# Reordering the beat of two top-2 expert stages: routing, statistics and gates one beat closer to their use, tokens turned ahead of the mix

### Which function is being tuned?

```python
router_probs = jax.nn.softmax(x @ router_w + router_b, axis=-1)
top_p, top_i = jax.lax.top_k(router_probs, K)             # K = 2 of E = 8
top_p = top_p / jnp.sum(top_p, axis=-1, keepdims=True)
expert_out = jnp.einsum('bnd,edc->bnec', x, expert_w) + expert_b
gathered = jnp.take_along_axis(expert_out, top_i[..., None], axis=2)
return jnp.einsum('bnk,bnkc->bnc', top_p, gathered)
...
t = t + _L1_ffn_ref(_ln_t(t), L1_ffn_router_w, L1_ffn_router_b, L1_ffn_expert_w, L1_ffn_expert_b)
```

### Which lines change?

On VectorE the statistics and norm in beat n are those of beat n+2 instead of n+3, and the route that of n+1 instead of n+2; they stand between the products of the first half. On TensorE the turning of the gates moves from inside the first mix to the start of the beat, and the first half's tokens are turned ahead of the first mix, the second half's after it. On ScalarE `root` moves behind `save_mixed(n, 1)`. In t3 the loads of columns are issued two later. The prologues are shortened to fit. Amounts of work are the same.

```diff
--- before.py
+++ after.py
@@ -1647,20 +1647,18 @@
             keep_gates(0)
             for i in range(2):
                 spread_gates(0, i)
-                if rows is not None:
-                    load_columns(7 + i)
             for n in range(NB):
                 if rows is None and XR <= n + 4 < NB:
                     load(n + 4)
-                if rows is not None and 2 * n + 9 < 2 * NB:
-                    load_columns(2 * n + 9)
+                if rows is not None and 2 * n + 7 < 2 * NB:
+                    load_columns(2 * n + 7)
                 if n > 0:
                     store(n - 1)
                 if n + 1 < NB:
                     keep_gates(n + 1)
                     spread_gates(n + 1, 0)
-                if rows is not None and 2 * n + 10 < 2 * NB:
-                    load_columns(2 * n + 10)
+                if rows is not None and 2 * n + 8 < 2 * NB:
+                    load_columns(2 * n + 8)
                 if n + 1 < NB:
                     spread_gates(n + 1, 1)
             store(NB - 1)
@@ -1757,27 +1755,28 @@
                     dve.tensor_tensor(z[:, i, q, :], z[:, i, q, :], ht[:, m.k % HR, i, :], ALU.mult).then_inc(z_ready, 1)
 
             def beat(n):
-                weigh(n, 0, [0, 1])
-                if n.plus(1).within(NB):
+                stats_due, route_due = n.plus(2).within(NB), n.plus(1).within(NB)
+                if stats_due:
+                    stats(n.plus(2))
+                weigh(n, 0, [0])
+                if route_due:
+                    route(n.plus(1))
+                weigh(n, 0, [1])
+                if stats_due:
+                    norm(n.plus(2))
+                weigh(n, 0, [2])
+                if route_due:
                     gate(n.plus(1))
-                weigh(n, 0, [2, 3])
-                if n.plus(3).within(NB):
-                    stats(n.plus(3))
+                weigh(n, 0, [3])
                 weigh(n, 1, range(4))
-                if n.plus(2).within(NB):
-                    route(n.plus(2))
-                if n.plus(3).within(NB):
-                    norm(n.plus(3))
 
             first = Beat(0, 0, 0)
-            for i in range(2):
-                stats(first.plus(i))
-                norm(first.plus(i))
-            stats(first.plus(2))
+            stats(first)
+            norm(first)
+            stats(first.plus(1))
             route(first)
-            norm(first.plus(2))
+            norm(first.plus(1))
             gate(first)
-            route(first.plus(1))
             over_beats(dve, beat, link, 3 + 11 + 1 + 3)
 
         @block.scalar
@@ -1846,9 +1845,9 @@
                     save_turned(m, 1)
                     for i in range(2):
                         save_logits(m, i)
+                save_mixed(n, 1)
                 if n.plus(3).within(NB):
                     root(n.plus(3))
-                save_mixed(n, 1)
                 finish(n, 0)
                 if due:
                     gap(m)
@@ -1867,9 +1866,9 @@
             root(first)
             prepare(first)
             root(first.plus(1))
-            root(first.plus(2))
             gap(first)
             prepare(first.plus(1), first)
+            root(first.plus(2))
             gap(first.plus(1))
             over_beats(act, beat)
 
@@ -1910,11 +1909,9 @@
                 pe.transpose(pT[0][:, 0:128], gates[:, m.k % 2, :, :].rearrange("p e j -> p (e j)"),
                              ident[:, :]).then_inc(gates_turned, 1)
 
-            def mix(m, i, gates_of=None):
+            def mix(m, i):
                 since(pe, oc_saved, 2 * m.n + i - 1)
                 for q in range(4):
-                    if gates_of and q == 2:
-                        turn_gates(gates_of, 4 * m.n + 7)
                     pe.wait_ge(z_ready, 8 * m.n + 4 * i + q + 1)
                     for s in range(2):
                         ins = pe.matmul(pO[i][64 * s:64 * s + 64, :], ew[:, q, :], z[:, i, q, 512 * s:512 * s + 512],
@@ -1946,10 +1943,13 @@
             def beat(n):
                 m = n.plus(2)
                 due = m.within(NB)
-                mix(n, 0, n.plus(1) if n.plus(1).within(NB) else None)
+                if n.plus(1).within(NB):
+                    turn_gates(n.plus(1), 4 * n.n + 7)
                 if due:
-                    for i in range(2):
-                        turn(m, i)
+                    turn(m, 0)
+                mix(n, 0)
+                if due:
+                    turn(m, 1)
                     route(m)
                 mix(n, 1)
                 for i in range(2):
```

### What did one profiled run look like?

One profiled execution on the slowest core, in us unless ns is written; L12 is line 12 of the kernel. 1 busy time (PEld: TensorE's weight loads), 2 busy tenths in 40 slices (PEclk: granted clock), 3 DMA queues, 4 the chain that ended last, 5 costly groups with the idle time before them and its releaser, 6 DMA issues. The chain is left out here.

```text
span 6677.6 us, 132203 instructions
## 1 busy us (share of the span) xinstructions
PE 5252.8 (79%) x45758; PEld 3438.3 (51%) x45758; DVE 4291.0 (64%) x9710; ACT 3674.1 (55%) x6942; POOL 1268.9 (19%) x1164
## 2 busy tenths in 40 slices
PE   6777777663896888669996999712999999958887
PEld 4555555422453333259996999301555555523332
DVE  6666666687322898772223344778777777758896
ACT  4555555465443777462224322636766677747665
POOL 3333333305221000150000000023111111121110
PEclk9888888785898999869998999856999999979999
DMA  1111011233232888520000022524666666628777
GB/s 28 27 32 34 19 27 27 58 91 89 74 87 85 276 279 273 195 86 0 0 0 0 0 81 99 136 64 94 83 84 85 82 84 83 83 78 250 235 240 221
DMA packets 794230, 645.98 MB, mean 97 GB/s; under 512 B 496551, under 2 KB 644199, under 8 KB 793779
## 3 DMA queue, kind: packets, MB, share of 16 engines
q1 hardware_dynamic: 792755, 639.06, 38.6%
q0 software_dynamic: 1024, 1.05, 0.1%
HBM read 549.78 MB, written 90.20 MB: 96 GB/s over the span
## 5 line engine op out<-in xcount | busy, mean ns | idle before, releaser
L2343 PE MATMUL sw_pC<-sw_row,sw_wc 128*128 128x128 f32 x10160 | 1158.6, 274 | 56.2 <-DVE sw_row L2218 55.0
L2343 PEld LDWEIGHTS sw_pC<-sw_row,sw_wc 128*128 128x128 f32 x10160 | 1147.4, 191 | 58.3 <-DVE sw_row L2218 55.6
L2777 PE MATMUL sp_pC<-sp_work,sp_bands 64*64 64x512 f32 (+11 forms) x14592 | 985.8, 428 | 43.6 <-issue 43.6
L2206 DVE SCALAR_TENSOR_TENSOR sw_row<-sw_pC,sw_y 128x128 f32<-128x128 f32 x1016 | 337.7, 332 | 791.3 <-PE sw_pC L2343 791.3
L2777 PEld LDWEIGHTS sp_pC<-sp_work,sp_bands 64*64 64x64 f32 x14592 | 599.4, 133 | 433.3 <-issue 364.3
L2716 ACT ACTIVATE sp_pC<-sp_pC,sp_par 128x512 f32<-128x512 f32 x832 | 598.4, 741 | 370.8 <-PE sp_pC L2777 347.1
L1757 DVE TENSOR_TENSOR t_z<-t_z,t_ht 128x1024 f32<-128x1024 f32 x512 | 621.2, 1263 | 73.1 <-issue 35.9
L1920 PE MATMUL t_pO<-t_z,t_ew 128*64 128x512 f32 x2048 | 524.5, 632 | 104.6 <-DVE t_z L1757 101.0
L2275 ACT ACTIVATE sw_y<-sw_row 128x128 f32 (+1 forms) x762 | 266.1, 349 | 591.6 <-DVE sw_row L2206 591.6
L2673 DVE TENSOR_TENSOR sp_work<-sp_work,sp_pC 128x512 f32<-128x512 f32 x512 | 351.4, 688 | 169.2 <-ACT sp_pC L2716 168.7
L308 POOL TENSOR_TENSOR wa_sc<-wa_sc,wa_sm 128x1024 f32<-128x1024 f32 x128 | 243.5, 1902 | 603.3 <-DVE wa_sm L404 603.3
(11 more groups left out here) (369 smaller groups left out, 10407.9 us busy)
## 6 DMA issues: line engine op xcount, KB each, us to landing
t_z<-gate_rows SPq DMA_DIRECT2D x512, 512.0 KB, 7.4
sp_bands<-windows SPq DMA_DIRECT2D x128, 512.0 KB
c_spent<-tokens SPq DMA_DIRECT2D x128, 256.0 KB, 2.6
cb_xs<-tokens SPq DMA_DIRECT2D x128, 256.0 KB, 2.8
wa_xs<-in_x SPq DMA_DIRECT2D x64, 256.0 KB, 2.8
tokens<-wa_xt SPq DMA_DIRECT2D x128, 128.0 KB, 2.3
tokens<-cb_h SPq DMA_DIRECT2D x64, 256.0 KB, 2.4
t_xs<-tokens SPq DMA_DIRECT2D x32, 512.0 KB, 9.7
```

The lines of the kernel that those rows point to most:

```text
L2206: dve.scalar_tensor_tensor(row[par][c][:, :, PAD:PAD + P2], pC[c][:, 0:2 * P2].rearrange("p (b w) -> p b w", b=2), 0.0, line(sweep, c, i), ...
L2343: ins = pe.matmul(pC[c][:, 0:2 * P2], wc[:, sweep, m, :], row[1 - par][c][:, :, m:m + P2], start=(m == 0), stop=(m == 4))
L2777: ins = pe.matmul(out[halves[to], :, low * lo:low * hi], band[halves[k], (NV * g + j) % BANDS, q, AT[k][tap], :], v[halves[k], :, low * at ...
```

### How long did it take before?

| | before |
|---|---|
| median of three executions | 6681.86 us |
| the profiled execution's own time; its span | 6679.32 us; 6677.6 us |
| products (L1757) of t1: first and last start | 2167.2 and 2765.3 us |
| products (L1757) of t3: first and last start | 5968.0 and 6648.7 us |
| one product, median | 1219 ns |
| stretch 2300 to 2600 us (in t1): PE, DVE, ACT busy | 246.80, 262.94, 219.12 us |
| the same stretch: granted TensorE clock, DMA share, GB/s | 0.98, 0.83, 276 |
| stretch 6300 to 6600 us (in t3): PE, DVE, ACT busy | 245.53, 258.27, 205.35 us |
| the same stretch: granted TensorE clock, DMA share, GB/s | 0.94, 0.78, 238 |
| TensorE's wait between the two turns in two beats of t1 | 1.12 and 1.59 us (weight load: 1.35 and 1.82) |
| VectorE waiting for spread gates: t1; t3 | 6.0 us; 29.5 us |

### What was predicted before the run?

VectorE was taken to bound the first top-2 stage's beat of 18.13 us; 74 us more there and 51 in the second, less 5 for shorter prologues, made 6682 + 125 - 5 = 6802 us, range 6730 to 6900.

### Faster or slower?

The edit cost 2.5% of the run time.

The changed kernel takes 6849.03 us (median of four executions, 6845.38 to 6851.96) against 6682.80 us: 166 us more, a ratio of 1.0249 (95% interval 1.0231 to 1.0267). It is slower. Its profiled execution took 6859.88 us, its span is 6858.1 us; the spans of the two profiled executions lie 180.5 us apart.

The account below looks back on a forecast made before the run.

Parts of the forecast that it names:

- Ring two: First top-2 stage: turning tokens before the first mix makes TensorE wait for ScalarE's finish and normalise; 20.1 us a beat.
- The beat that the sum started from: First top-2 stage: 18.13 us between two gate instructions, bounded by VectorE, whose only wait shown was 0.17 us.
- Ring one: First top-2 stage: gates to memory, spread back, through products, routing and norm to next gates; 21.8 us (19 to 22).
- damped by its image transfers: Second top-2 stage: beats already average 21.3 us with image transfers queued, so only 1.6 us more a beat, +51 us.
- The shorter prologue: Start of each top-2 stage: the shortened prologue gives back 2 or 3 us a stage.

### Why was the prediction right in direction and short in size?

The main cause of the 166 us: TensorE turns the first half's tokens ahead of the first mix. That turn needs the tokens that ScalarE normalises only after it has finished the beat before, so finish, normalise and the saving of the gates stand bare between two beats where the mix used to cover them. Moving only that turn back behind the mix brings the kernel from 6849.0 to 6724.8 us. TensorE's new order alone, put into the kernel before, makes it 151 us slower.

**Ring two, TensorE and ScalarE: the right mechanism, with a term missing.** This is the way from the last mix of a beat through ScalarE's finish and normalise to the next turn of tokens. The prediction said that a beat would be 20.1 us, 2.0 more than before, since 3.8 us of finish and normalise come into the open and a wait of up to 1.8 us between the two turns of tokens goes. The wait between the turns did go, and the bare stretch was 4.43 us instead of 3.8; the saving of the gates (0.26 us), which follows normalise, is in it too. But an ordinary beat was 21.33 us, against 18.61 before. The missing term is TensorE's clock. After the bare stretch, in which TensorE was busy for 0.33 of 4.30 us, the granted clock was 0.61 over the next 1.70 us, and 0.50 in another beat. The turn behind it took 1.60 us, where the second turn of the beat took 1.09, and the mix 4.75, where the second took 3.65: 1.61 us together. In another beat they took 1.94 and 5.59 us. With four matmuls put into each of the two idle parts, which do no useful work, the turn took 1.06, the mix 3.65 and the beat 19.7 us: the 1.61 us were gone and the kernel took 6755.1 us, 94 us less than without them. So more than half of the loss is the slow clock after the idle stretch, and not the stretch itself.

The kernel before had shown the effect where its program loop, six beats long, starts anew. There TensorE stood idle for 4.62 us, and the first half of the mix behind it took 3.42 us instead of 1.94:

```profile
2442.01 3.42 PE L1920 MATMUL t_pO<-t_z,t_ew 128*64 128x512 f32 x8 [4.62 <-DVE t_z L1757]
...
2460.52 1.94 PE L1920 MATMUL t_pO<-t_z,t_ew 128*64 128x512 f32 x8
...
2463.59 2.21 PE L1920 MATMUL t_pO<-t_z,t_ew 128*64 128x512 f32 x8 [0.65 <-DVE t_z L1757]
```

**The beat that the sum started from** was too short as well. The prediction took 18.13 us, from the one beat in six behind the start of the loop, and read from it that VectorE waits only 0.17 us for another engine. The ordinary beats took 18.61 us, with a wait of 0.67 us for ScalarE's exp. Without the slow clock the new order thus made a beat 1.1 us longer (18.61 to 19.7), not 2.0. What the sum left out on this side can be read in the lines: the first mix of before stood in two pieces (1.94 and 2.21 us) with a wait of 0.65 us for products between them; now it runs in one piece, 3.65 us at full clock. The two terms left out, the clock (+1.6 us) and the mix's own waits, have opposite signs.

The Trainium skill, in "TensorE: Matmul & The Clock Gate", Part 1 (the HAM clock gate), says that TensorE runs at 1.2 GHz by default and after idling and at 2.4 GHz once it has been busy. The trace agrees: behind the idle stretch the granted clock was 0.50 (2441.00 to 2443.50 us), then 0.63, and 1.00 from 2449.00 us on. The Trainium skill tells on the same page, under "HAM oscillation", of a kernel in which a wait in every tile makes the clock fall in every tile. Here it was a beat instead of a tile, and the wait was for another engine instead of a transfer.

**Ring one, gates through memory: put at 19 to 22 us, and it did not bind.** This is the way of the gates out to memory, back spread over the partitions, through the products and the routing to the next gates. The prediction put it at 21.8 us, the longer of the two rings, or 19 if the first spread landed early; it took 3.7 us for the writing and 7.2 us for a spread. In the changed kernel these landed after 2.7 and 5.8 us, while fewer bytes a microsecond were moved (239 against 276 GB/s). Nor did the two stand end to end: the buffer for the spread gates holds one beat, and the spread now waits for the mix that frees its place, not for the writing. SyncE's waits in the first top-2 stage, before and then after (us in total, times, longest):

```profile
SPq L1623 <- DMA gate_rows<-t_gs: 98.9, 32, 6.1
SPq L1473 <- PE t_pO L1920: 63.3, 30, 4.1
...
SPq L1623 <- DMA gate_rows<-t_gs: 5.8, 4, 3.2
SPq L1473 <- PE t_pO L1917: 218.4, 61, 3.9
```

So the late mix makes the spreads late. VectorE did wait for them, 90.5 us in the first of the two stages against 6.0 before, and 69.7 against 29.5 in the last. These waits are not the main cause: in an ordinary beat VectorE waited 0.90 us for the first spread, and routing behind it waited 0.33 us more for TensorE's logits in any case. With the tokens' turn put back behind the mix VectorE still waited 58.3 us for spreads in the first stage, and yet the kernel took 124 us less. And with the gates saved ahead of normalising, which shortens this ring and lengthens the other, the kernel took 6941.6 us, 93 us more.

**The size.** The prediction took 2.3 us more a beat in the first top-2 stage and 1.6 in the last, 74 and 51 us. Measured were 97.5 and 88.9 us by the stages' products in the profiled executions. The last stage was expected to be damped by its image transfers, and it was hardly damped: the wait in front of the first turn came there too, 77.6 us in 30 beats, and over 6300 to 6600 us its granted clock fell from 0.94 to 0.84. The time, 6849.0 us, lies in the range given, 6730 to 6900, but 47 us above the forecast of 6802. That it came so near is partly luck: the 2.3 us lie between the 2.0 of ring two and the 3.7 of ring one, which did not bind, and without the 94 us of the clock the kernel takes 6755.1 us, 47 us below the forecast.

**The shorter prologue** was to give back 2 or 3 us a stage. The first product of the first stage started at 2165.7 instead of 2167.2 us, but with the same prologue it started at 2160.8 us in the kernel that saves the gates first, so the scatter is larger than the gain, and it is not shown.

**What stays open.** With TensorE's order of before, the changed kernel is still 37 us slower than the kernel before (ratio 1.0051, 1.0034 to 1.0067). That is what the new order on VectorE, ScalarE and SyncE costs. In that kernel TensorE's wait between the two turns of tokens grew from at most 1.6 to at most 2.4 us (in total 30.9 instead of 21.5 us over 2300 to 2600 us, in the first top-2 stage), the granted clock is 0.88 against 0.98, and the logits' matmuls behind that wait took 560 ns in the mean instead of 391. So part of the 37 us is likely the same effect behind another wait; which of the moved steps makes that wait longer was not tried.

### What carries over to other kernels?

When a step is moved ahead on an in-order engine, ask what that engine did while the step's inputs were being made: here the first mix covered 4.4 us of another engine's work, and the new order gave that cover up to save a wait of 1.1 to 1.8 us. Take the length of a beat from several in a row: one beat here was not like the others. Price an idle stretch of TensorE at its length and what the clock costs behind it, read from how long the same matmuls take there and elsewhere in the beat; matmuls without a use, put into the stretch and no longer than it, tell the two apart. Two rings of like length are told apart by moving one step from the one into the other. Ask also what the wait in front of a transfer is for: here the transfer back waited for its buffer to come free, not for the data.

### What did the runs show of the hardware?

A matmul of f32 with 256 columns onto 128 rows took 0.46 us and shows as two records (7 of them as x14, 3.19 us). Taken for half of that, the filling let the turn start 1.6 us later in each beat and hid most of the gain (6830.8 us with 14, 6755.1 us with 8).

Behind an idle stretch of 4.4 us, one in each beat of some 21.3 us, the granted clock was 0.50 in one beat and 0.61 in the next, and the mean over 300 us was 0.88. Just before the second of them TensorE had been busy for 3.90 of 4.00 us (2456.00 to 2460.00) at a granted clock of 1.00. With 8 matmuls of 0.46 us in that stretch, the mean was 0.97.

Idle stretches of like length did not always cost the same. In the kernel with both turns of tokens behind the mix, the mix took 3.65 us behind a wait of 2.09 us and 5.29 us behind one of 2.10 us in the next beat.
